# Choosing v rows by products with one-hot matrices instead of by indirect gathers, in a two-layer network on one core

## The edit

The 128 value gathers and the table of v in DRAM go. A position is split into its chunk of 128 (high part) and its row in the chunk (low part). The low parts go to DRAM as bf16 and come back on all 128 partitions. GpSimd compares them with the partition number, which makes one-hot blocks of 128 x 4096 in bf16, one for each batch and side. It also splits v into three bf16 parts. TensorE multiplies the blocks with the parts, four chunks at a time, and ScalarE copies the heads' own columns to SBUF. GpSimd multiplies them by a mask of the chosen chunk and adds up the chunks. The loads of the first experts' weights stand earlier in SyncE's queue, and the transposes of the slot keys stand behind the products of batch 0.

```diff
...
@@ -181,6 +184,7 @@
         carve(NT * D + S + 2 * CAP)
         vnat = v3(carve(NT * D, at=nat_at), NT, D)
         sgb = v3(carve(3 * S, at=nat_at), 3, S)
+        vsel = carve(S, at=nat_at + 3 * S).rearrange("p (k c d) -> p k c d", k=2 * HG, c=TPB)
         slotk = carve(S, at=nat_at + NT * D)
         slots = carve(CAP, at=nat_at + NT * D + S)
         slotr = carve(CAP, at=nat_at + NT * D + S + CAP)
@@ -203,8 +207,13 @@
         heT = carve(2 * 2 * P, IC).rearrange("p (r c n) -> p r c n", r=2, c=2)
         ye = v3(carve(2 * D), 2, D)
         den_at = used[0]
-        absd = carve(DC * FF)
-        den = carve(4 * 4 * 4 * TPB, at=den_at).rearrange("p (k t c a) -> p k t c a", k=4, t=TPB, c=4)
+        den = carve(4 * 4 * 4 * TPB).rearrange("p (k t c a) -> p k t c a", k=4, t=TPB, c=4)
+
+        onehot = carve(2 * HG * P // 2, at=moe_at).bitcast(BF16).rearrange("p (s n) -> p s n", s=2)
+        absd = carve(DC * FF, at=moe_at + 2 * HG * P // 2)
+        last_part = moe_at + 2 * HG * P // 2 + DC * FF
+        vpart = [[carve(TPB * D // 2, at=last_part if (b, a) == (1, 2) else ex_at + (3 * b + a) * (TPB * D // 2))
+                  .bitcast(BF16) for a in range(PARTS)] for b in range(B)]
 
 
         w5 = carve(5 * DC * D, at=moe_at).rearrange("p (k c n) -> p k c n", k=5, c=DC)
...
@@ -418,10 +433,10 @@
             sp.wait_ge(s_fill, 1)
             sp.dma_start(tok_tab[N:PAD, :], zero).then_inc(s_tab, 16)
             for b in range(B):
-                sp.wait_ge(s_v, (b + 1) * TPB)
-                tiles = slice(b * TPB, (b + 1) * TPB)
-                sp.dma_start(val_tab.rearrange("(t p h) d -> p t (h d)", p=P, h=H0)[:, tiles, :], vnat[:, tiles, :])\
-                  .then_inc(s_vtab[b], 16)
+                sp.wait_ge(s_idx, b + 1)
+                for h4 in range(Q4):
+                    sp.dma_start(idx_dram[b, :, :, h4, :].rearrange("s g j -> g s j"),
+                                 idx_lo[HG * h4:HG * (h4 + 1), b, :, :]).then_inc(s_idxst[b], 16)
 
             sp.wait_ge(s_qpart, 2)
             for side in range(2):
@@ -450,6 +465,9 @@
                     n = (2 * b + side) * TOPK
                     sp.dma_start(k_dram[:, side, b, :, :].rearrange("a h j -> h a j"), dkparts[:, :, n:n + TOPK])\
                       .then_inc(s_kst, 16)
+            sp.wait_ge(s_qmp, 2)
+            for u in range(SLOTS):
+                weights(u, slice(0, 1))
             sp.wait_ge(s_kst, 16 * 2 * B)
             sp.wait_ge(s_fill, 2)
             for side in range(2):
@@ -474,11 +492,7 @@
                                      q_v[a, :, group, :]).then_inc(s_qxl, 16)
 
             sp.wait_ge(s_qst, 16 * 2 * PARTS * Q4)
-            sp.wait_ge(s_qmp, 2)
-            weights(0, slice(0, 1))
             q_rows(slice(0, 1))
-            for u in range(1, SLOTS):
-                weights(u, slice(0, 1))
             sp.wait_ge(s_lp, 4)
             q_rows(slice(1, 2))
 
@@ -542,18 +556,50 @@
                   .then_inc(s_sc[i], 16)
 
 
-            def value_gather(n):
-                group, rest = divmod(n, 8)
-                if n % (NV // B) == 0:
-                    b = n // (NV // B)
-                    pool.wait_ge(s_vidx, b + 1)
-                    pool.wait_ge(s_vtab[b], 16)
-                side, c = divmod(rest, 4)
-                b, g4 = divmod(group, 8)
-                col = (2 * b + side) * HG + 4 * g4 + c
-                nc.gpsimd.indirect_dma_start(vals[:, group, side, c, :], None, val_tab,
-                                             bass.IndirectOffsetOnAxis(ap=vidxT[:, col:col + 1], axis=0))\
-                  .then_inc(s_vg if n >= 8 else s_vg0, 16)
+            def split_v(b):
+                v = vnat[:, b * TPB:(b + 1) * TPB, :].rearrange("p t d -> p (t d)")
+                high, mid, low = vpart[b]
+                pool.wait_ge(s_v, (b + 1) * TPB)
+                nc.gpsimd.tensor_copy(high, v).then_inc(s_vsp, 1)
+                pool.wait_ge(s_vsp, 4 * b + 1)
+                nc.gpsimd.tensor_tensor(v, v, high, ALU.subtract).then_inc(s_vsp, 1)
+                pool.wait_ge(s_vsp, 4 * b + 2)
+                nc.gpsimd.tensor_copy(mid, v).then_inc(s_vsp, 1)
+                pool.wait_ge(s_vsp, 4 * b + 3)
+                nc.gpsimd.tensor_tensor(low, v, mid, ALU.subtract).then_inc(s_vsp, 1)
+
+            def spread_index(b):
+                pool.wait_ge(s_idxst[b], 16 * Q4)
+                if b:
+                    pool.wait_ge(s_vmm, 4 * b)
+                for side in range(2):
+                    nc.gpsimd.dma_start(onehot[:, side, :], idx_dram[b, side].rearrange("g a j -> (g a j)")
+                                        .partition_broadcast(P)).then_inc(s_bidx[2 * b + side], 16)
+
+            def make_onehot(b):
+                for side in range(2):
+                    pool.wait_ge(s_bidx[2 * b + side], 16)
+                    nc.gpsimd.tensor_scalar(onehot[:, side, :], onehot[:, side, :], const("slot"), None, ALU.is_equal)\
+                      .then_inc(s_oh, 1)
+
+            def pick_values(b):
+                pool.wait_ge(s_mask, b + 1)
+                pool.wait_ge(s_ev, 4 * b + 4)
+                nc.gpsimd.tensor_tensor(vsel, vsel, picked[:, b, :, :].unsqueeze(3).broadcast_to([P, 2 * HG, TPB, DV]),
+                                        ALU.mult).then_inc(s_pk, 1)
+                pool.wait_ge(s_pk, 3 * b + 1)
+                nc.gpsimd.tensor_tensor(vsel[:, :, 0:2, :], vsel[:, :, 0:2, :], vsel[:, :, 2:4, :], ALU.add)\
+                  .then_inc(s_pk, 1)
+                pool.wait_ge(s_pk, 3 * b + 2)
+                for side in range(2):
+                    heads = slice(side * HG, (side + 1) * HG)
+                    last = nc.gpsimd.tensor_tensor(
+                        vals[:, b * 8:(b + 1) * 8, side, :, :],
+                        vsel[:, heads, 0, :].rearrange("p (k g) d -> p k g d", k=8),
+                        vsel[:, heads, 1, :].rearrange("p (k g) d -> p k g d", k=8), ALU.add)
+                    if side == 0:
+                        last.then_inc(s_pk, 1)
+                last.then_inc(s_vals, 1)
 
             def token_gather(e):
                 if e >= SLOTS:
@@ -569,28 +615,23 @@
                                              ye[:, e % 2, :], None, compute_op=ALU.add)\
                   .then_inc(s_sc[e % 2], 16)
 
-            NV = B * 2 * HG
-            FIRST, SECOND = 51, 68
-            done = 0
-            while done < FIRST:
-                value_gather(done)
-                done += 1
+            split_v(0)
+            spread_index(0)
+            split_v(1)
+            make_onehot(0)
+            pick_values(0)
+            spread_index(1)
+            make_onehot(1)
             pool.wait_ge(s_sidx, 1)
             pool.wait_ge(s_tab, 32)
+            pool.wait_ge(s_vmm, 8)
             for e in range(SLOTS):
                 token_gather(e)
-            while done < SECOND:
-                value_gather(done)
-                done += 1
+            pick_values(1)
             for e in range(E):
                 if e + SLOTS < E:
                     token_gather(e + SLOTS)
                 routed_add(e)
-                for _ in range(2 if e % 8 == 1 else 1):
-                    if done < NV:
-                        value_gather(done)
-                        done += 1
-            assert done == NV
             for half in range(B):
                 rsqrt(1, half)
             pool.wait_ge(s_w5, 16)
@@ -706,8 +747,6 @@
                 last.then_inc(s_q32, 1)
             act.wait_ge(s_q32, B)
             nc.scalar.activation(qparts[:, :, 0, :], q32, ACT.Copy).then_inc(s_qp0, 1)
-            act.wait_ge(s_qr, 2)
-            nc.scalar.activation(qparts[:, :, 1, :], qrest, ACT.Copy).then_inc(s_qp0, 1)
             act.wait_ge(s_lgs, 1)
             nc.scalar.activation(sc[:, :, 0:E], lg, ACT.Exp).then_inc(s_lge, 1)
 
@@ -727,8 +766,7 @@
                 rows = SROWS[i // B]
                 act.wait_ge(s_shp, i + 1)
                 if i == 3:
-                    for b in range(B):
-                        act.wait_ge(s_vtab[b], 16)
+                    act.wait_ge(s_vsp, 4 * B)
                 if i < 3:
                     nc.scalar.activation(sh1[0:rows, i, :], PS[2 * i][0:rows, :], ACT.Copy)
                     nc.scalar.activation(hs[0:rows, i // B, (i % B) * S:(i % B + 1) * S], PS[2 * i + 1][0:rows, :],
@@ -736,10 +774,32 @@
                 nc.scalar.activation((sga, sgb)[i // 3][0:rows, i % 3, :], PS[2 * (i % 3)][0:rows, :], ACT.Tanh,
                                      scale=0.5).then_inc(s_sht, 1)
 
+            def values_out(b, n):
+
+                if n == 0:
+                    if b:
+                        act.wait_ge(s_vals, b)
+                    else:
+                        act.wait_ge(s_vsp, 4 * B)
+                act.wait_ge(s_vmm, 4 * b + n + 1)
+                bank = PS[6 + n % 2][:, :].rearrange("p (k c a d) -> p k c a d", k=HG // 2, c=TPB, a=Q4)
```

(109 more changed lines are left out.)

## What the kernel has to compute

```python
def _L0_attn_ref(x, Wq, Wk, Wv, Wo):        # x (2, 512, 256), 128 heads, top_k 32, d_v 2
    q = jnp.einsum('bsd,hd->bhs', x, Wq)
    keys = jnp.einsum('bsd,hd->bhs', x, Wk)
    v = jnp.einsum('bsd,ed->bse', x, Wv).reshape(B, S, H, dv).transpose(0, 2, 1, 3)
    k_idx = jnp.argsort(keys, axis=-1)
    k_sorted = jnp.take_along_axis(keys, k_idx, axis=-1)
    v_sorted = jnp.take_along_axis(v, k_idx[..., None], axis=2)
    top_keys, bot_keys = k_sorted[:, :, -k:], k_sorted[:, :, :k]
    top_vals, bot_vals = v_sorted[:, :, -k:, :], v_sorted[:, :, :k, :]
    attn_top = jax.nn.softmax(q[..., None] * top_keys[:, :, None, :], axis=-1)
    attn_bot = jax.nn.softmax(q[..., None] * bot_keys[:, :, None, :], axis=-1)
    ...
x = x + _L0_attn_ref(xn, ...) + _L0_ffn_ref(xn, ...)   # the ffn: 64 experts, 6 for each token, and a shared one
```

## The kernel as it stood

| what | value |
| --- | --- |
| time, median of 3 runs | 595.86 us (593.79 to 596.78) |
| span of the profiled execution | 591.2 us |
| TensorE busy | 447.3 us (76%) |
| GpSimd busy | 373.3 us (63%) |
| VectorE busy | 332.6 us (56%) |
| ScalarE busy | 212.7 us (36%) |
| DMA, mean | 128 GB/s, 75.40 MB |
| chain that ended last | GpSimd 41%, TensorE 24%, issue 20%, VectorE 6%, DMA 5%, ScalarE 4% |

### One profiled run, no edit

One profiled execution on the slowest core, in us unless ns is written; L12 is line 12 of the kernel. 1 busy time (PEld: TensorE's weight loads), 2 busy tenths in 40 slices (PEclk: granted clock), 3 DMA queues, 4 the chain that ended last, 5 costly groups with the idle time before them and its releaser, 6 DMA issues.

```text
span 591.2 us, 8720 instructions
## 1 busy us (share of the span) xinstructions
PE 447.3 (76%) x2288; PEld 274.1 (46%) x2288; DVE 332.6 (56%) x905; ACT 212.7 (36%) x552; POOL 373.3 (63%) x354
## 2 busy tenths in 40 slices
PE   3930870688888877787787788889768979988967
PEld 1720420255555534454454454557633456655645
DVE  4899985144434444444444344453375676767874
ACT  1424220234433434234443344332047174443322
POOL 6057777777777877777777777763143602446764
PEclk9985895588988899889999888899968989999997
DMA  9501618257877888888887778882520000000002
GB/s 322 218 13 32 172 22 208 65 128 207 202 182 193 212 202 189 189 197 205 200 197 189 190 192 193 220 192 28 166 95 1 1 0 1 1 1 3 2 1 71
DMA packets 49983, 75.40 MB, mean 128 GB/s; under 512 B 14552, under 2 KB 31288, under 8 KB 49784
## 3 DMA queue, kind: packets, MB, share of 16 engines
q1 hardware_dynamic: 32968, 53.74, 30.2%
q0 software_dynamic: 16992, 21.38, 19.7%
HBM read 58.31 MB, written 15.99 MB: 126 GB/s over the span
## 4 chain that ended last, share of the span: by engine, by line
POOL 41%; PE 24%; issue 20%; DVE 6%; DMA 5%; ACT 4%; POOLq 0%; ACTq 0%; DVEq 0%
POOL big L554 20%; PE ps L1368 15%; POOL routed L568 10%; POOL big L561 10%; DMA routed<-big 3%; PE ps L1632 3%; PE ps L1651 3%; PE ps L1373 1%; DVE big L1345 1%; ACT big L835 1%; DVE big L976 1%; DVE big L973 1%; PE ps L1644 1%; DMA big<-routed 1%; DVE big L980 1%
## 5 line engine op out<-in xcount | busy, mean ns | idle before, releaser
L1368 PE MATMUL ps<-big 128*128 128x352 f32 (+4 forms) x768 | 231.4, 448 | 11.3 <-ACT big L759 8.8
L1368 PEld LDWEIGHTS ps<-big 128*128 128x128 f32 (+2 forms) x768 | 149.1, 204 | 71.6 <-issue 21.2
L554 POOL DMA_INDIRECT big<-val_tab,big x128 | 125.2, 978 | 60.0 <-issue 38.7
L568 POOL DMA_INDIRECT routed<-big x64 | 103.7, 1621 | 33.7 <-issue 16.2
L1373 PE MATMUL ps<-cst,big 128*128 128x128 f32 x144 | 31.0, 303 | 64.1 <-DMA big<-tok_tab,big 60.9
L1081 DVE SCALAR_TENSOR_TENSOR big<-big,ps 128x176 f32<-128x176 f32 x64 | 21.6, 337 | 101.6 <-ACT big L754 101.6
L561 POOL DMA_INDIRECT big<-tok_tab,big x64 | 62.1, 970 | 22.7 <-issue 17.7
L1089 DVE COPY big<-ps 88x256 f32<-88x256 f32 x64 | 26.9, 421 | 68.7 <-PE ps L1460 67.2
L749 ACT ACTIVATE big<-ps 128x256 f32<-128x256 f32 x64 | 24.6, 384 | 109.9 <-PE ps L1373 109.7
L1373 PEld LDWEIGHTS ps<-cst,big 128*128 128x128 f32 x144 | 17.2, 147 | 83.5 <-DMA big<-tok_tab,big 58.9
L1368 PE MATMUL ps<-xnT,big 128*128 128x512 f32 (+1 forms) x104 | 52.3, 661 | 2.1 <-ACT xnT L686 2.1
(11 more groups left out here) (183 smaller groups left out, 634.5 us busy)
## 6 DMA issues: line engine op xcount, KB each, us to landing
big<-in_w SPq DMA_DIRECT2D x64, 352.0 KB
big<-in_w SPq DMA_DIRECT2D x64, 160.0 KB
big<-q_dram SPq DMA_DIRECT2D x144, 32.0 KB
routed<-big POOLq DMA_DIRECT2D x2, 1152.0 KB
big<-val_tab,big POOLq DMA_INDIRECT x128, 2.3
big<-routed SPq DMA_DIRECT2D x4, 512.0 KB, 5.4
q_dram<-big SPq DMA_DIRECT2D x24, 64.0 KB
tok_tab<-xn SPq DMA_DIRECT2D x1, 1280.0 KB, 5.3
```

What stands on the lines that cost most here:

```text
L554: nc.gpsimd.indirect_dma_start(vals[:, group, side, c, :], None, val_tab, bass.IndirectOffsetOnAxis(ap=vidxT[:, col:col + 1], axis=0))\
L568: nc.gpsimd.indirect_dma_start(routed[e % 2], bass.IndirectOffsetOnAxis(ap=sidx[:, e:e + 1], axis=0), ye[:, e % 2, :], None, compute_op=AL ...
L1368: last = nc.tensor.matmul(o, w, m, start=(n == 0), stop=(n == len(pairs) - 1))
```

## Timing with the edit

The kernel now needs 5.2% less time.

The changed kernel takes 564.54 us (median of 4 runs, 562.31 to 565.56), beside 594.83 us for the kernel before in the same comparison. The ratio is 0.948, with a 95% interval of 0.944 to 0.951. The profiled execution went from a span of 591.2 to 560.3 us, 30.9 us less.

The account below looks back on a forecast made before the run. The prediction took GpSimd's gapless queue of indirect DMAs to bound the kernel: 595.9 us, less 38 in the expert loop, plus 13 in the head, gives 571 us, between 558 and 588; faster by over 0.5% had 0.87.

Parts of the forecast that it names:

- Loop: Expert loop on GpSimd: without value gathers all 60 steps run at 3.86 us instead of 4.49, giving back 38 us.
- the next limit: Expert loop: GpSimd already waits for ScalarE's scaled outputs, which wait for products and earlier adds to land; 3.86 us per expert.
- the gather's 1.28 us: Expert loop: a value gather holds GpSimd for 0.97 us and a gap of 0.30; not all can be had.
- Head: Before the first routed add: token gathers start 16 us later, about 3 us come back from 17 value gathers; +13 us.
- upper price: One-hot block of 128x4096 on GpSimd: at most 8.3 us, from a 128x512 product at 1039 ns; 6.6 taken.
- from the chosen indices to the first block: Head: indices at 34 us, through DRAM and back by 49.
- two calls with their copies: Head: after two blocks by 62 us, two last calls by 72; after two blocks by 102, last calls by 112.
- the picking with the second spread of the indices: Head: follows the two last calls at 72 us and is done by 89.
- A call of 48 products: Head, TensorE: 5 us per call, from a bf16 weight load of about 0.105 us; token gathers wait for eight calls.
- the chain: Head: indices at 34 us, two blocks by 62, two by 102, slot transposes and slot arithmetic by 115, then token gathers.
- Between the token gathers and the first routed add: Head: the 17 value gathers there are gone, giving back about 3 us, since outputs were ready at 123.3.
- The rival of the prediction: Strongest way to slower: blocks 13 us each, +26 on the chain, loop at 4.3 us per expert; 624 us; slower 0.08.

## Review

### Why the prediction was right, and where two of its terms were off

The forecast was 571 us (558 to 588), and 564.5 us was measured. The main cause is GpSimd's queue in the expert loop. Before, it issued three indirect DMAs for an expert, back to back, 4.565 us per expert. Without the value gathers one expert takes 3.898 us, and 59 steps give 39.3 us back; the head takes 6.5 of them and the stretch behind the loop 1.9, so the span falls by 30.9 us. With the loop's gathers left out of the kernel before, it took 560.3 us and 3.99 us per expert. With GpSimd kept busy by tiny powers of 128x5 elements at their places, and nothing moved by DMA, the changed kernel took 596.6 us and 4.438 us per expert: 32 of the 39.3 us gone, from powers that lengthen a round by 1.13 us where a gather took 1.28. So the gain hangs on GpSimd's time.

- **Loop, forecast 38 us, measured 39.3.** The pace was read from the end of the loop before, where no value gathers were left: 3.86 us. That was the right row to read, as it already held the next limit. Taking all of the gather's 1.28 us off would have given 75 us. The prediction counted the step at 396.08 us as the 61st routed add; it is the 60th. So there were 59 steps of 4.565 us, not 60 of 4.49, and with the same 3.86 us they would give back 41.6. That slip was worth 3.9 us, and the pace of 3.90 us instead of 3.86 takes 2.2 of them back. Being within 1.3 us is in part luck.
- **What the next limit is.** The prediction named waits for scaled outputs and for adds to land. That was half of it. Two rings (buffers used in turn, each filled again only when it is free) close at about 3.90 us: two output buffers, and four token buffers whose gather waited for the scaled output because the gate lies in the same buffer. With the add ahead of the gather the first ring was freed and the second closed at 4.342 us per expert (592.7 us in all). With the gate copied aside both were freed: 3.407 us per expert and 538.6 us. The same edit on the kernel before gave 589.9 us, as there the queue is the limit.
- **Head, forecast +13 us, measured +6.5.** The token gathers were to start 16 us later and start 8.8 us later. Terms were mis-sized in opposite ways, so that the sum is this near is luck. A one-hot block of 128x4096 was put at 6.6 us, with 8.3 as an upper price from a 128x512 product on GpSimd. It took 11.1 us on average, and 10.6 undisturbed, so the "upper price" wasn't one, and the four blocks took 18.5 us more than forecast. The other steps took less: from the chosen indices to the first block 9.9 us instead of 15, two calls with their copies 4.4 instead of 10, twice, and the picking with the second spread of the indices 8.2 instead of 17. A call of 48 products was put at 5 us from a weight load of 0.105 us; two calls took 3.07 us. The loads do take 0.106 us each, but 384 of them keep the engine busy for 12.0 us only, so they overlap:

  ```profile
  L1432 PEld LDWEIGHTS ps<-big 128*128 128x128 bf16 x384 | 12.0, 106 | 23.3 <-POOL big L582 15.2 <-issue 8.1
  ```

  So the chain had batch 0's blocks done at 62 us, and they were at 67.1; the second batch's at 102, and they were at 101.0; the slot indices at 115, and they were at 107.7.
- **Between the token gathers and the first routed add** the forecast had about 24.5 us (27.5 before, less 3 for the 17 value gathers that stood there); it was 25.3. This stretch is not set by the token gathers alone. With the blocks on VectorE they came 10.3 us earlier, and TensorE then waited 4.59 us for the rows of q.
- **Not foreseen: GpSimd's blocks hold VectorE.** Two small one-input steps of VectorE on 128x32 and 128x64 elements took 3.53 and 10.58 us, each ending with a block. With the blocks on VectorE they took 0.18 and 0.20 us. The Trainium skill, "GPSIMD Engine Reference", section 1, says that GpSimd's SBUF interfaces are shared with VectorE, with contention for VectorE's instructions in a 2-port mode or with two SBUF inputs; the trace agrees that the two contend, but not that two inputs make the difference. When those steps were rewritten with two inputs, they passed beside a running block in 0.23 us, a later step was held for 8.34 us instead, and the time stayed at 564.5 us. The hold is not what delays the token gathers: they start 7.0 us after the end of the last block in either kernel (101.0 and 108.0 us, 105.1 and 112.1), and VectorE's sort (done at 101.9 and 100.9) is ready before TensorE can take it up, at 105.3 and 109.5. It delays the stores of q, and TensorE waited 2.36 us for the rows of q, so by this trace (an estimate) it costs at most 2.4 of the 6.5 us.
- **The price of the engine chosen for the blocks.** On VectorE a block took 1.28 us, and the kernel 556.2 us, 8.3 us less than with the blocks on GpSimd (5.9 us less between the profiled executions). The Trainium skill, "GPSIMD Engine Reference", section 4.1, puts GpSimd's one-input steps at roughly line rate. A cast on GpSimd took 1.0 ns per element here, but the comparison 2.6, and 8.3 times as long as VectorE for the same block, so the measurement decides against using that rule for this comparison.

The rival of the prediction (624 us, with blocks of 13 us each and a loop of 4.3 us per expert) had the blocks nearly right (11.1 us) and the loop wrong (3.90).

With both edits, the blocks on VectorE and the gate copied aside, the kernel took 525.1 us, 0.885 of the kernel before.

### What to carry to other kernels

Where a queue of an engine is full, the pace of a later stretch in which one kind of its work has run out tells what is gained by taking that kind away; the duration of the instruction overstated it here (75 us against 39.3). Then ask what closes next: list each ring of buffers with what frees it, since a small operand kept in a large buffer (a gate beside the tokens) can hold it for two more stages, and a 128x1 copy of 0.2 us was worth 26 us here. The wide comparison on bf16 belonged on VectorE, which had room for it. And where a long GpSimd instruction runs beside a chain of small VectorE steps, look in the timeline for steps that end with it, and for what is queued behind them.

### What the runs showed that was not expected

- The order of two indirect DMAs on GpSimd (token gather and routed add) moved the kernel by 28 us (564.5 to 592.7), with all work the same.
- A comparison of 128x4096 bf16 took 10.6 us on GpSimd, 12.65 us where VectorE ran two-input steps of 128x1024 beside it, and 1.28 us on VectorE. GpSimd's cast of 128x1024 took 1.03 us, 1.0 ns per element, but the comparison 2.6 ns per element.
- The granted clock of TensorE in the loop went from a mean of 0.92 to 1.00 (the upper of its two levels, 2.4 GHz), while its idle time per expert fell from 0.88 to 0.46 us. (Busy 217.20 of 269.40 us before and 202.79 of 230.10 after.)
- In the fastest loop (gate copied aside, 3.407 us per expert) TensorE was busy for 98% of the time between 200 and 300 us and the DMA engines for all of it, at 268 GB/s, beside 194 GB/s in the kernel before. Which of the two sets its pace wasn't tested.
